# Node pass of a graph kernel: a small root moved from ScalarE to VectorE, and the parts of an update spread over slots

### What is the reference?

```python
h = jnp.maximum(_layernorm(x, axis=-1), 0.0)           # (x - mean) / sqrt(var + 1e-5)
x = x + segment_sum(h[src] * edge_weight[:, None], dst)
h = jnp.maximum(_layernorm(x, axis=-1), 0.0)           # "x1": its variance's root is what is changed
for _ in range(4):                                     # gated update of every node
    a = segment_sum(transformed[etypes, src], dst)     # zero for a node that no edge reaches
    r = sigmoid(i_r + h_r); z = sigmoid(i_z + h_z); n = tanh(i_n + r * h_n)
    h = (1.0 - z) * n + z * h
```

### What was edited?

Three things change in the node pass. ScalarE's Sqrt and VectorE's reciprocal give way to an inverse root on VectorE: a first guess from the bits of the variance (one operation) and two Newton steps of three operations each, on 128x8 numbers, placed between larger operations; the squares are scaled on ScalarE and a constant column adds the epsilon. An update's subtraction, product and sum are interleaved with other slots' parts, and its sum comes one slot later (two after its argument). TensorE turns a result three slots after its gates instead of two, and the additions to x, the second norm and the stores move accordingly.

```diff
-            nc.scalar.activation(sq1[:].rearrange("p j d -> p (j d)"), p_s[b][:], ACT.Square).then_inc(s_sq1, 1)
-            def deviation_x1(c):
-                if live(c, C):
-                    act.wait_ge(s_var1, c + 1)
-                    nc.scalar.activation(st1[:, 2], st1[:, 1], ACT.Sqrt, bias=m.eps[:, 0:1], scale=1.0 / D).then_inc(s_dev1, 1)
+            nc.scalar.activation(sq1[:, :, 0:D], p_s[b][:].rearrange("p (j d) -> p j d", d=D), ACT.Square,
+                                 scale=(SPREAD / D) ** 0.5).then_inc(s_sq1, 1)
...
-                    stage, t, u = slot((q + 6) % 8)
-                    i = (two if stage else one) - (1 if q < 2 else 0)
+                    stage, t, u = slot((q + 5) % 8)
+                    i = (two if stage else one) - (1 if q < 3 else 0)
                     if live(i, NI):
                         turn_out(i, stage, t, u)
...
-            def update(i, stage, t, u):
-                ch.then(nc.vector.tensor_tensor(d, f, c, ALU.subtract))
-                dve.wait_ge(s_z[stage], n + 1)
-                ch.then(nc.vector.tensor_tensor(d, d, zg[:, stage, u], ALU.mult))
-                nc.vector.tensor_tensor(fT[:, stage, u, t, :], d, c, ALU.add).then_inc(s_f[stage], 1)
+            def subtract(i, stage, t, u):
+                dve.wait_ge(s_cand[stage], n + 1)
+                nc.vector.tensor_tensor(dif[:, stage, u], f, cand[:, stage, u], ALU.subtract).then_inc(s_chg[stage], 1)
+            def multiply(i, stage, t, u):
+                dve.wait_ge(s_chg[stage], 2 * n + 1)
+                dve.wait_ge(s_z[stage], n + 1)
+                nc.vector.tensor_tensor(d, d, zg[:, stage, u], ALU.mult).then_inc(s_chg[stage], 1)
+            def finish(i, stage, t, u):
+                dve.wait_ge(s_chg[stage], 2 * n + 2)
+                nc.vector.tensor_tensor(fT[:, stage, u, t, :], dif[:, stage, u], cand[:, stage, u], ALU.add).then_inc(s_f[stage], 1)
...
+            def root_x1(c, part):
+                    if part == 0:
+                        ins_ = nc.vector.tensor_scalar(y.bitcast(I32), v.bitcast(I32), -0.5, SEED, ALU.mult, ALU.add)
+                    else:
+                        dve.wait_ge(s_ch1, 7 * c + part)
+                        if part in (1, 4):
+                            ins_ = nc.vector.tensor_tensor(t, y, y, ALU.mult)
+                        elif part in (2, 5):
+                            ins_ = nc.vector.tensor_tensor(u, t, v, ALU.mult)
+                        else:
+                            ins_ = nc.vector.scalar_tensor_tensor(out=y, in0=u, scalar=less, in1=y, op0=ALU.add, op1=ALU.mult)
...
             def scale_x1(c, b):
-                    dve.wait_ge(s_dev1, c + 1)
-                    Chain(dve, s_ch1, c).then(nc.vector.reciprocal(st1[:, 3], st1[:, 2]))
+                    dve.wait_ge(s_ch1, 7 * c + 7)
...
             # VectorE, slot q of a body
                     argument(here, stage, t, u)
+                    # q % 4 == 0: variance_x1      q % 4 == 1: root_x1 part 3
+                    subtract(at, *last)            # slot q - 1
+                    # q % 4 == 0: root_x1 part 0   q % 4 == 1: part 4
-                    if q == 7 and live(two, NI):
-                        add_x(two, 0)
-                    if q == 1 and live(n2, NI):
-                        add_x(n2, 1)
+                    if q in (0, 2) and live(n2, NI):
+                        add_x(n2, q // 2)
-                    update(i, stage, t, u)         # slot q - 1
+                    finish(i, *done)               # slot q - 2
+                    # q % 4 == 0: part 1           q % 4 == 1: part 5
                     norm2(n2, q)
+                    multiply(at, *last)            # slot q - 1
+                    # q % 4 == 0: part 2           q % 4 == 1: part 6, sum_first_half, scale_x1
```

More of the change, by code:

```diff
@@ L32 @@
 EPS = 1e-5
+SEED = float(0x5F1FFFF9)
+FIRST_K, FIRST_C = 0.703952253, 2.38924456
+SPREAD = (0.5 * FIRST_K ** 3) ** -2
 RING = 4
@@ L523, in nodes_and_sum @@
         x1T = sb("x1T", [P, 2, L])
-        sq1 = sb("sq1", [P, 8, D])
-        st1 = sb("st1", [P, 4, 8])
+        sq1 = sb("sq1", [P, 8, D + 1])
+        st1 = sb("st1", [P, 5, 8])
         fs0 = sb("fs0", [P, 2, 8, D])
@@ L585, in nodes_and_sum @@
         s_var1 = sem("x1_variance")
-        s_dev1 = sem("x1_deviation")
         s_ch1 = sem("x1_norm_chain")
@@ L702, in body @@
                     store_f0_rows(window(j, -1), 1)
+                    store_x1(window(j, 0), 0)
+                    store_f0_turned(window(j, -1), 1)
                 else:
@@ L706, in body @@
                 store_rows(one, FIRST, 0, 0)
-                if summing:
-                    store_x1(window(j, 0), 0)
                 store_rows(two, SECOND, 0, 0)
-                if summing:
-                    store_f0_turned(window(j, -1), 1)
+                if live(j + 1, NI):
+                    sp.wait_ge(s_tin, 2 * j + 2)
+                    settle(sp, s_tick)
+                    load_f0(j + 1)
                 store_rows(one, FIRST, 0, 1)
@@ L728, in body @@
                         sp.dma_start(both(xb[:]), pair_rows(m.ins["x"], two)).then_inc(s_xb, 16)
[L729 to L733, removed]
                 if summing:
@@ L738, in body @@
                     load_x(j + 1, 1)
-                store_rows(one, FIRST, 1, 0)
+                store_rows(two, SECOND, 0, 1)
                 if summing:
@@ L742, in body @@
                     store_f0_turned(window(j, 0), 0)
+                store_rows(one, FIRST, 1, 0)
             load_f0(0)
@@ L1052, in body @@
                         candidate(*here)
-                    if summing and q % 4 == 0:
-                        deviation_x1(window(j, q // 4 - 1))
                     if summing and q == 2:
@@ L1075, in _ @@
         def _(dve):
+            nc.vector.memset(sq1[:, :, D:D + 1], EPS * SPREAD)
             for t in (xa, xb):
@@ L1109, in argument @@
                                                op0=ALU.add, op1=ALU.mult).then_inc(s_pre[stage], 1)
-            def update(i, stage, t, u):
+            def subtract(i, stage, t, u):
                 n = 4 * i + 2 * t + u
-                ch = Chain(dve, s_chg[stage], 2 * n)
                 if t == 0:
@@ L1117, in update @@
                     f = fT[:, stage, u, 0, :]
-                c, d = cand[:, stage, u], dif[:, stage, u]
                 dve.wait_ge(s_cand[stage], n + 1)
-                ch.then(nc.vector.tensor_tensor(d, f, c, ALU.subtract))
+                nc.vector.tensor_tensor(dif[:, stage, u], f, cand[:, stage, u], ALU.subtract).then_inc(s_chg[stage], 1)
+            def multiply(i, stage, t, u):
+                n = 4 * i + 2 * t + u
+                d = dif[:, stage, u]
+                dve.wait_ge(s_chg[stage], 2 * n + 1)
                 dve.wait_ge(s_z[stage], n + 1)
-                ch.then(nc.vector.tensor_tensor(d, d, zg[:, stage, u], ALU.mult))
+                nc.vector.tensor_tensor(d, d, zg[:, stage, u], ALU.mult).then_inc(s_chg[stage], 1)
+            def finish(i, stage, t, u):
+                n = 4 * i + 2 * t + u
+                dve.wait_ge(s_chg[stage], 2 * n + 2)
                 if not is_below(i, 1):
@@ L1136, in norm2 @@
             def norm2(i, q):
-                if q == 3:
+                if q == 4:
                     dve.wait_ge(s_x2, 2 * i + 2)
                     nc.vector.tensor_reduce(st2[:, 0], xb[:], AX.X, ALU.add).then_inc(s_ch2, 1)
-                if q == 4:
+                if q == 5:
                     dve.wait_ge(s_ch2, i + 1)
@@ L1153, in variance_x1 @@
                     nc.vector.tensor_reduce(st1[:, 1], sq1[:], AX.X, ALU.add).then_inc(s_var1, 1)
+            def root_x1(c, part):
+                if live(c, C):
+                    v, y, t, u = st1[:, 1], st1[:, 2], st1[:, 3], st1[:, 4]
+                    if part == 0:
+                        dve.wait_ge(s_var1, c + 1)
+                        ins_ = nc.vector.tensor_scalar(y.bitcast(I32), v.bitcast(I32), -0.5, SEED, ALU.mult, ALU.add)
[6 more added lines that the diff above has]
+                        else:
+                            less = -FIRST_C if part == 3 else -3.0 / FIRST_K ** 2
+                            ins_ = nc.vector.scalar_tensor_tensor(out=y, in0=u, scalar=less, in1=y, op0=ALU.add, op1=ALU.mult)
+                    ins_.then_inc(s_ch1, 1)
             def scale_x1(c, b):
                 if live(c, C):
-                    dve.wait_ge(s_dev1, c + 1)
-                    Chain(dve, s_ch1, c).then(nc.vector.reciprocal(st1[:, 3], st1[:, 2]))
+                    dve.wait_ge(s_ch1, 7 * c + 7)
                     if not is_below(c, 2):
@@ L1162, in scale_x1 @@
                     nc.vector.scalar_tensor_tensor(out=fs0[:, b], in0=p_s[b][:].rearrange("p (j d) -> p j d", d=D), scalar=0.0,
-                                                   in1=bc(st1[:, 3], 2, [P, 8, D]), op0=ALU.max, op1=ALU.mult).then_inc(s_fr, 1)
```

(46 more changed lines are left out.)

### What did one profiled run look like?

The page is one execution under the profiler, slowest core; times in us unless marked ns, Lnnn a source line. Parts: engine busy times, 40 slices in busy tenths (PEclk is TensorE's granted clock), DMA queues, the critical chain, the costliest instruction groups (busy, mean ns, idle before and its releaser), DMA issues. The chain is left out here.

```text
span 6162.9 us, 69925 instructions
## 1 busy us (share of the span) xinstructions
PE 4111.3 (67%) x13096; PEld 2028.6 (33%) x13096; DVE 4254.2 (69%) x6220; ACT 2813.6 (46%) x4941; POOL 4064.9 (66%) x3983
## 2 busy tenths in 40 slices
PE   0029899877777759897997998799968871113221
PEld 0014444444443334443443444344434430001110
DVE  4768899888888857776776777677756655556431
ACT  1346667676777745554554555444433331220000
POOL 4877777743333367766775777577557757774777
PEclk9999999999999979999999999899989995555555
DMA  4876555454545444443443444354445552223331
GB/s 136 288 253 215 192 179 177 155 169 148 165 148 163 149 139 121 124 122 99 122 122 100 121 121 124 105 140 136 137 103 150 145 132 78 77 78 94 99 97 53
DMA packets 689523, 843.31 MB, mean 137 GB/s; under 512 B 171078, under 2 KB 327213, under 8 KB 689396
## 3 DMA queue, kind: packets, MB, share of 16 engines
q1 hardware_dynamic: 556664, 715.00, 35.3%
q0 software_dynamic: 129648, 125.85, 10.9%
q10 hardware_dynamic: 3084, 1.14, 0.1%
HBM read 420.11 MB, written 425.30 MB: 137 GB/s over the span
## 5 line engine op out<-in xcount | busy, mean ns | idle before, releaser
L415 POOL DMA_INDIRECT step_g<-f_rows,lab_i x1568 | 1562.8, 997 | 657.8 <-issue 469.8
L799 POOL DMA_INDIRECT nd_g<-h_and_label,src_i x392 | 413.9, 1056 | 573.4 <-ACT sgn_t L1032 465.2
L1450 DVE COPY_PREDICATED step_p_m<-step_mask,step_wb 128x512 f32<-128x512 uint8 x588 | 411.8, 700 | 349.4 <-ACT step_wb L1397 309.7
L1358 PE MATMUL step_p_w<-step_gT,wT 128*128 128x512 f32 x1176 | 609.6, 600 | 6.2 <-ACT step_wb L1397 6.2
L776 POOL DMA_INDIRECT nd_xg<-in_x,dst_i x392 | 438.2, 1118 | 190.5 <-issue 119.1
L2000 POOL DMA_INDIRECT out<-attend_o,last_i x392 | 411.4, 1049 | 179.4 <-issue 118.9
L415 POOL DMA_INDIRECT typed_g<-h_rows,lab_i x392 | 403.0, 1028 | 189.4 <-issue 119.2
L790 POOL DMA_INDIRECT h_and_label<-slot,lab_at x392 | 428.5, 1093 | 134.1 <-issue 127.1
L415 POOL DMA_INDIRECT logits_g<-h_rows,lab_i x392 | 371.9, 949 | 153.2 <-issue 119.2
L1397 ACT ACTIVATE step_wb<-step_p_w,bias 128x512 f32<-128x512 f32 x588 | 400.5, 681 | 131.7 <-PE step_p_w L1358 131.7
L1108 DVE SCALAR_TENSOR_TENSOR nd_pre<-nd_p_n,bias,nd_rg 128x512 f32<-128x512 f32 x392 | 293.2, 748 | 170.8 <-ACT nd_rg L975 129.7
(11 more groups left out here) (280 smaller groups left out, 9940.4 us busy)
## 6 DMA issues: line engine op xcount, KB each, us to landing
f_rows<-nd_ro SPq DMA_DIRECT2D x294, 256.0 KB, 3.7
h_rows<-nd_cen SPq DMA_DIRECT2D x98, 512.0 KB, 3.8
step_mask<-masks SPq DMA_DIRECT2D x392, 128.0 KB
step_fT<-f_turned SPq DMA_DIRECT2D x196, 256.0 KB
f_turned<-step_fn SPq DMA_DIRECT2D x147, 256.0 KB, 2.0
f_rows<-step_rows SPq DMA_DIRECT2D x147, 256.0 KB
h_and_label<-nd_hx SPq DMA_DIRECT2D x49, 528.0 KB
f_rows<-nd_h SPq DMA_DIRECT2D x49, 512.0 KB, 3.1
```

The costliest lines, as they stand in the source:

```text
L415: nc.gpsimd.indirect_dma_start(out=g[:, c % RING, j, :], out_offset=None, in_=table, in_offset=bass.IndirectOffsetOnAxis(ap=idx[:, 8 * c + ...
L799: nc.gpsimd.indirect_dma_start(out=g[:, c % 2, j, :], out_offset=None, in_=m.ht, in_offset=bass.IndirectOffsetOnAxis(ap=m.src_i[:, 8 * c + ...
L1358: pe.matmul(p_w[:], lhsT=m.wT[:, WK + k, :], rhs=gT[:, h], start=True, stop=True).then_inc(s_w, 1)
L1450: nc.vector.copy_predicated(p_m[h][:], mask[:, h, k], wb[:, k - 1]).then_inc(s_sel, 1)
```

### How long did it take before?

| | before |
|---|---|
| median of 3 runs | 6164.74 us |
| span of the profiled execution | 6162.9 us |
| TensorE matmul busy | 4111.3 us (67%) |
| VectorE busy | 4254.2 us (69%) |
| ScalarE busy | 2813.6 us (46%) |
| GpSimd busy | 4064.9 us (66%) |

### Faster or slower?

About level: a run takes 0.13% more time than it did.

The changed kernel takes 6164.64 us (median of 20 runs, 6154.75 to 6171.51) against 6155.9 us before (20 runs, 6146.24 to 6168.23): a ratio of 1.0013, 95% interval 1.0007 to 1.0019. No gain, and a loss of a tenth of a per cent.

What follows compares the result with a forecast made beforehand. VectorE was taken to set the pace where the change acts; 22 summing bodies gaining 5.0 us each (110) and 28 others 1.3 us each (36) made about 146 us less: 6019 us, between 5965 and 6080.

Steps and rivals of the forecast that it cites:

- The barrier behind the pass hands any gain straight to the end: At the end of the node pass: time saved in the pass shortens the kernel in full, about 146 us.
- the sum: Over the node pass: 22 summing bodies gain 110 us and 28 others 36 us, about 146 us less.
- the stated range: For the whole kernel's time: between 5965 and 6080 us, around 6019 us.
- the first phase's gain, 36 us of the forecast: In the 28 bodies without summing: interleaving saves 1.3 us each, 36 us.
- 2.7 was the bound: On VectorE, per body: 14 added tiny operations at the reciprocal's 195 ns cost up to 2.7 us.
- 5.0 was forecast: In each of 22 summing bodies: 6.0 - 2.3 + 1.3 = 5.0 us gained, 110 us in all.
- 6.0 - 2.3 = 3.7: Per summing body: 6.0 us of VectorE's idle time nearly all removed, against tiny operations of 2.7 less two reciprocals, 0.4.
- 1.3 was forecast: Interleaving on VectorE, every body: two links an update give 1.6 to 3.2 us, about half kept, 1.3 us.
- x's loads ... don't get quicker: In bodies without summing: VectorE's waits for x's loads, 21.9 us in 400, stay, one reason for keeping only about half.
- The rival that was named: Gates four slots on wait for later update results: 0.5 us in 400 slots, 200 us, ending at 6219; slower: chance 0.03.
- the clock that the forecast hoped for: Whole kernel: a clock that no longer falls in TensorE's pauses may give some us; no size stated.

### Why was the prediction wrong?

It forecast 6019 us, a gain of 146, by two mechanisms, the root on VectorE and the interleaving, and both work, at about the size that it gave them or above. It failed on GpSimd, which it never looked at, in two steps; the second weighs more. The first phase here means the bodies ahead of summing, and a link is an operation of VectorE that waits for the one just before it.

- **"The barrier behind the pass hands any gain straight to the end": this step failed.** Inside the pass stands a second meeting point: summing can begin only when GpSimd has gathered 392 columns, scattered 392 columns of labels, one indirect DMA each, and gathered the first messages. Before, ScalarE waited 3.6 us in all for messages: the first phase and GpSimd ended almost together, the last scatter starting at 1234.8 us and the first weighing of messages at 1258.9. What the first phase gains beyond that is waiting time. The changed kernel stood there for 204.0 us, until 1375.7: it came to this point 87 us earlier (at 1171.7 us instead of 1258.9) and left it 117 us later. With half of the scatter left out, and nothing else altered, the kernel took 5965.9 us against 6156.0 before. **That wait for GpSimd's scatter is the main cause of the measured outcome.**
- **The interleaving itself moved the meeting point back, a cost that the sum put at nothing.** The last scatter started at 1362.0 us, 127 us later. Between 750 and 1050 us GpSimd passed 163 scatters instead of 212. With the three parts of an update one behind the other again, and the new root kept, it passed 214, and the kernel took 6085.3 us; with the old root and the interleaving, the scatter ended as late as in the changed kernel, and the kernel took 6231.1. One wait put back between two operations of VectorE, at the same traffic, gave 186 scatters and 6125.3 us. Without these 127 us the changed kernel would have ended near 6038 us, still in the stated range (an estimate, 6164.64 less 127): the overlooked meeting point takes the first phase's gain, 36 us of the forecast, and the slower scatter takes the summing bodies' as well.
- **The balance.** From the last scatter's start to the last centring product near the end of the pass (2236.0 us before, 2237.7 after) the pass took 1001 us before and 876 after. Later by 127, shorter by 125: nothing is left, whatever the bodies gained.
- **The root: right, in mechanism and about in size.** VectorE's idle time ahead of the tanh's argument fell from 59.8 to 16.5 us in the 400 us from 1500; the tiny operations take 157 ns, so 14 of them 2.2 us a body, where 2.7 was the bound. A summing body went from 43.8 to 38.1 us (73 and 84 slots in 400 us): 5.7 us, where 5.0 was forecast for root and interleaving together. With the interleaving and the old root it takes 41.6, so the root gives 3.5 us, where 6.0 - 2.3 = 3.7 was forecast; with the new root and the update's parts one behind the other it takes 40.5, so the interleaving gives 2.4 there, where 1.3 was forecast.
- **The first phase: the interleaving about as forecast, another part of the change put at nothing.** 121 slots in 400 us instead of 108 are 26.4 us a body instead of 29.6: 3.2 us, where 1.3 was forecast. With the update's parts one behind the other again 115 pass, 27.8 us a body: so the interleaving gives 1.4 us. The other 1.8 come with what that run kept, the additions to x and the turning of results, both placed later. The forecast had put them at nothing ("x's loads ... don't get quicker"): the loads need not get quicker if they are awaited later. VectorE's idle time ahead of the additions fell from 26.4 us in 400 to 4.6, and to 0.7 in that run; TensorE's waits for a sum that it is to turn fell from 132.9 us in the whole kernel to 15.8, and to 1.0. Which of the two weighs more was not tried. TensorE is now busy for 298.08 of 300 us.
- **The rival that was named did not come.** A result that comes a slot later does not hold the gates up: none of TensorE's gate products is listed as waiting for a sum, and in the first phase it could not run so full if they did. The way to no gain was another: an engine whose slack had not been looked at. Nor did the clock that the forecast hoped for give much: from 1500 to 1900 us the granted clock was 0.93 of full speed before and 0.95 after, both near the upper of its two levels.

### What carries over to other kernels?

Before a gain in one stage is added to the end, look for every place where another queue hands something over in between, and ask of each engine when it would be done: GpSimd's chain of some 1150 us (83.0 to 1234.8) ended just ahead of the phase that was to be sped up (1258.9), and the row of its last scatter would have shown it. Where GpSimd issues indirect DMAs that lie on the path, VectorE's small gaps may be what lets it work: closing them can cost there what it gains here. Part of the gain was to be had by leaving the links in (6085.3 us); whether a later start of summing would keep more of it was not tried.

### What did the runs show of the hardware?

A GpSimd indirect DMA of 0.98 us (median) took up to 4.43 us while VectorE ran operations with two SBUF operands without a gap. Of the 66 that took over 1.3 us in 280 us of the changed kernel's scatter, 42 ended 0.89 to 0.95 us after the start of an operation of VectorE with one tensor in SBUF and one in PSUM, and 17 ended 0.85 or 0.86 us after the end of one behind which VectorE idled; 7 ended so after the start of an operation with two SBUF operands, with no gap to be seen. Busy share does not tell it: VectorE was busy for 281 us of 300 with 163 scatters, for 285 with 186 once it waited once a slot, and for 283 with 214 in the kernel that kept its links. The Trainium skill, page "SBUF — State Buffer", section "Who interferes with whom", states that a VectorE instruction with two SBUF inputs contends with a GpSimd instruction that reads SBUF, and one with at most one SBUF input, outside certain modes, does not. The trace agrees, with 4.43 us beside 0.98, if the scatter's DMA, whose indices and labels lie in SBUF, is taken as one that reads it. That it is the place of the operands and not another trait of these operations was read from the trace; moving an operand to PSUM was not tried.
